# A transformer block on eight cores: where the third normalisation is done, and the order of work at a step's boundary

### Which function is being tuned?

```python
h1 = _ln(x, n1_g, n1_b)
x = _attn(h1, h1, q1, k1, v1, o1_w, o1_b, heads) + x         # 20 heads of 16
h2 = _ln(x, n2_g, n2_b)
x = _attn(h2, context, q2, k2, v2, o2_w, o2_b, heads) + x
h3 = _ln(x, n3_g, n3_b)
proj = h3 @ ff_w1 + ff_b1                                    # 320 -> 2560
a, g = jnp.split(proj, 2, axis=-1)
ff = a * jax.nn.gelu(g, approximate=False) @ ff_w2 + ff_b2   # 1280 -> 320
return ff + x
```

### What does the change do?

It has these parts.

- The third normalisation of an element (statistics, normalised rows, six transposes, split) is done in the next step's attention; the last elements, and the draining steps, keep it among the FF tiles. It is a plain (x - mean) * rstd.
- Its gain is multiplied into the FF weight when that is scaled, and its bias goes through 60 small products (3 for each of 20 columns) into the FF bias, once, in step -1.
- The slots of the score ring at the step's boundary are given by hand; VectorE does the split of the next element's first transposes one block later.
- The cross maxima begin in block 1 rather than 3, one a block from block 2 to 5.
- The context's transposes move from the cross scores to block 3 of the self scores, into an attention-output bank.
- The three bf16 parts of the reciprocals are made in four instructions instead of five, behind the reciprocal itself: one cast and three subtractions, two of which stand side by side.
- The first normalisation of element i+2 is done among tiles 5 and 6, not 8 and 9; the residual's copy of x has a load of its own.

```diff
-        MAX2_AT = {3: (0, 1), 4: (2, 3), 5: (4, 5), 6: (6, 7)}
+        MAX2_AT = {1: (0, 1), 2: (2,), 3: (3,), 4: (4,), 5: (5,), 6: (6, 7)}
...
-        MT_AT, TR2_AT = 8, 9
+        MT_AT, TR2_AT, TR3_AT = 8, 8, 3
...
-                turn = [(("mt", 0), QKV, mt_row[0], 1)] if key == MT_AT else []
+                turn = [(("mt", 0), QKV, mt_row[0], 1, 0)] if key == MT_AT else []
...
+            for g in range(NG):
+                units += [(("st2", g), CROSS, exp_done[1], g + 1)]
+                if g == TR3_AT and SELF in on:
+                    units += [(("tr", 2), FFN, tr_lo[2], 1)]
...
                 if m == TR2_AT:
-                    units += [(("tr", 2), CROSS, tr_lo[2], 1)]
-                    units += [(("st", 0), QKV, exp_done[0], 1)]
+                    if QKV not in on:
+                        units += [(("late", 2), CROSS, tr_lo[2], 1)]
+                    units += [(("st", 0), QKV, exp_done[0], 1, 1)]
...
     # ScalarE: scaling W1, and the attention
-                nc.scalar.activation(raw_w1(c), raw_w1(c), ACT.Copy, scale=sc[:, S_W1:S_W1 + 1]).then_inc(w1_scaled.sem, 1)
+                for s in range(3):
+                    last = nc.scalar.activation(raw_w1(c)[:, s], raw_w1(c)[:, s], ACT.Copy, scale=gs[:, 2, s:s + 1])
+                last.then_inc(w1_scaled.sem, 1)
...
                 for T in range(NT):
+                    if T == MT2_AT and CROSS in on:
+                        max_row(1, i - 1, ps_f2[1])
                     if SELF in on and T:
                         exps1(T, i, tab["st", T][0])
-                    if T == MT2_AT and CROSS in on:
-                        max_row(1, i - 1, ps_f2[1])
                 for g in range(NG):
                     if CROSS in on:
                         exps2(g, i - 1, tab["st2", g][0], on)
+                    if g == TR3_AT and FFN in on and SELF in on:
+                        tr_hi_part(2, i - 2, flat[tab["tr", 2][0]])
...
     # TensorE: the new bias products, in step -1
+            def bias_w1(m):
...
+                for s in range(3):
+                    k = P if s < 2 else 64
+                    last = mm(ps_b1[:, m:m + 1], raw_w1(m // 2)[0:k, s, (m % 2) * P:(m % 2 + 1) * P], gb[0:k, 5, s:s + 1],
+                              start=(s == 0), stop=(s == 2))
...
                 for n in range(NT):
                     maxima1(n, 0, take(tab, ("max", n), -1))
+                    for m in range(2 * n, 2 * n + 2):
+                        last = bias_w1(m)
+                last.then_inc(pro_pe.sem, 1)
...
     # TensorE: the attention
+                    if SELF in on and T == CTX_AT:
+                        ctx_turn(i, take_pv(0, 1, i, on, bank_of))
                     if SELF in on and T % 2 and T > 1:
                         values1(T // 2 - 1, i, take_pv(0, T // 2 - 1, i, on, bank_of))
...
-                    if g == CTX_AT and SELF in on:
-                        ctx_turn(i, on)
+                    if g == TR3_AT and FFN in on and SELF in on:
+                        transposes(2, i - 2, flat[take(tab, ("tr", 2), i)])
...
                     pairs_maxima(m)
-                    if m == TR2_AT and CROSS in on:
-                        transposes(2, i - 1, flat[take(tab, ("tr", 2), i)])
+                    if m == TR2_AT and QKV not in on and CROSS in on:
+                        transposes(2, i - 1, flat[take(tab, ("late", 2), i)])
...
     # VectorE: the attention
                 for T in range(NT):
-                    if QKV in on and T == 0:
+                    if QKV in on and CROSS not in on and T == 0:
                         tr_lo_part(0, i + 1, ps_t0)
...
+                    if QKV in on and CROSS in on and T == 1:
+                        tr_lo_part(0, i + 1, ps_t0)
...
+                    if SELF in on and T == CTX_AT:
+                        ct_parts(i, pv_bank(0, 1))
...
+                if SELF in on and FFN in on:
+                    layer_norm(2, i - 2)
                 if SELF in on:
                     out_copy(0, NG - 1, i, pv_bank(0, NG - 1))
...
-                    if g == CTX_AT and SELF in on:
-                        ct_parts(i)
+                    if g == TR3_AT + 1 and FFN in on and SELF in on:
+                        tr_lo_part(2, i - 2, flat[tab["tr", 2][0]])
                     if g >= 1 and CROSS in on:
                         out_copy(1, g - 1, i - 1, pv_bank(1, g - 1))
+                    if g == 1 and FFN in on and SELF in on:
+                        normalise(2, i - 2, i)
...
     # VectorE: the reciprocal, and the tiles
-                for k in range(3):
-                    dve.wait_ge(rec_done[a].sem, rec_done[a].at(e, 2 * k + 1))
-                    V.tensor_copy(rec_part[a][:, k, :], rec[a][:]).then_inc(rec_done[a].sem, 1)
-                    if k < 2:
-                        dve.wait_ge(rec_done[a].sem, rec_done[a].at(e, 2 * k + 2))
-                        V.tensor_tensor(rec[a][:], rec[a][:], rec_part[a][:, k, :],
-                                        ALU.subtract).then_inc(rec_done[a].sem, 1)
+                dve.wait_ge(rec_done[a].sem, rec_done[a].at(e, 1))
+                V.tensor_copy(hi, rec[a][:]).then_inc(rec_done[a].sem, 1)
+                dve.wait_ge(rec_done[a].sem, rec_done[a].at(e, 2))
+                V.tensor_tensor(mid, rec[a][:], hi, ALU.subtract).then_inc(rec_done[a].sem, 1)
+                V.tensor_tensor(rec[a][:], rec[a][:], hi, ALU.subtract).then_inc(rec_done[a].sem, 1)
+                dve.wait_ge(rec_done[a].sem, rec_done[a].at(e, 4))
+                V.tensor_tensor(lo, rec[a][:], mid, ALU.subtract).then_inc(rec_done[a].sem, 1)
...
-                    if m == 5 and CROSS in on:
-                        centre3(i - 1, i)
-                    if m == 8 and CROSS in on:
-                        normalise3(i - 1)
-                    if m == 8 and NORM1 in on:
-                        layer_norm(0, i + 2)
-                    if m == 9 and NORM1 in on:
+                    if m == 6 and NORM1 in on:
                         normalise(0, i + 2, i)
-                    if m == TR2_AT and CROSS in on:
-                        tr_lo_part(2, i - 1, flat[tab["tr", 2][0]])
+                    if m == 6 and QKV not in on and CROSS in on:
+                        normalise(2, i - 1, i, "late")
```

More of the change, by code:

```diff
@@ L157, in xattn_block @@
         ps_pv, ps_t0 = ps_ff1, ps[:, 4:6, :].rearrange("p a b -> p (a b)")
-        (S_QKV, S_Q2, S_KV2, S_CTX, S_O1, S_O2, S_W1, S_H3, E1, E2, D1, D2, D3, T0) = range(14)
-        x_loaded, c_loaded = Event("x_loaded", 16), Event("c_loaded", 16)
+        (S_QKV, S_Q2, S_KV2, S_CTX, S_O1, S_O2, S_W1, E1, E2, D1, D2, D3, T0) = range(13)
+        x_loaded, xb_loaded, c_loaded = (Event(n, 16) for n in ("x_loaded", "xb_loaded", "c_loaded"))
         ln_stat = [Event(f"ln_stat{k}", 3) for k in range(3)]
@@ L183, in xattn_block @@
         den_spread = [Event(f"den_spread{a}", 16) for a in range(2)]
-        rec_done = [Event(f"rec_done{a}", 6) for a in range(2)]
+        rec_done = [Event(f"rec_done{a}", 5) for a in range(2)]
         rb_done = [Event(f"rb_done{a}", 1) for a in range(2)]
@@ L375, in xattn_block, with xhat_uses @@
                 (raw_o2, wo2_h, wo2_l, S_O2)]
-        XHAT = [(1, SELF, tr_done[1], 1), (2, CROSS, tr_done[2], 1)]
+        def xhat_uses(on):
+            uses = [(2, FFN, tr_done[2], 1), (1, SELF, tr_done[1], 1)] if SELF in on else []
+            if QKV not in on:
+                uses += [("late", CROSS, tr_done[2], 1)]
+            return uses
         block = ctx.enter_context(nc.Block())
@@ L403, in load_x, with load_xb @@
                 sp.wait_ge(ln_done[0].sem, ln_done[0].at(e - 1))
-                sp.wait_ge(xb_done[0].sem, xb_done[0].at(e - 1))
                 sp.dma_start(x_in[:], t["x"][e]).then_inc(x_loaded.sem, 16)
+            def load_xb(e):
+                sp.wait_ge(resid[0].sem, resid[0].at(e - 1))
+                sp.dma_start(xb1[:], t["x"][e]).then_inc(xb_loaded.sem, 16)
             def load_ctx(e):
@@ L469, in step @@
                     load_ctx(i)
-                if i == 0:
-                    sp.wait_ge(attn_lo.sem, attn_lo.at(0))
-                    sp.dma_start(rows3, t["rows3"]).then_inc(rows3_loaded.sem, 16)
+                if NORM1 in on and FFN in on:
+                    load_x(i + 2)
                 if LAST in on:
@@ L489, in step @@
                     spread_k2(i)
-                if NORM1 in on:
+                if NORM1 in on and FFN not in on:
                     load_x(i + 2)
+                if SELF in on and QKV in on:
+                    load_xb(i + 1)
                 if i == 0:
@@ L504, in _ @@
             sp.dma_start(sel[:], t["c_sel"]).then_inc(sel_loaded.sem, 16)
+            load_xb(0)
             sp.wait_ge(filled.sem, filled.at(0))
@@ L560, in add_bias @@
                     pool.wait_ge(resid[k - 1].sem, resid[k - 1].at(e))
-                if k < 2:
+                if k == 1:
```

(101 more changed lines are left out.)

57 lines of the change are left out of this document (20 added, 37 removed).

### What does the profiler show before the change?

The page is one execution under the profiler, slowest core; times in us unless marked ns, Lnnn a source line. Parts: engine busy times, 40 slices in busy tenths (PEclk is TensorE's granted clock), DMA queues, the critical chain, the costliest instruction groups (busy, mean ns, idle before and its releaser), DMA issues.

```text
span 733.4 us, 17096 instructions; the slowest of 8 cores (719.1 to 733.4 us)
## 1 busy us (share of the span) xinstructions
PE 606.0 (83%) x5754; PEld 424.8 (58%) x5754; DVE 475.9 (65%) x1016; ACT 309.2 (42%) x449; POOL 185.4 (25%) x189
## 2 busy tenths in 40 slices
PE   6655766866489997999799979997999888977887
PEld 6422433444246774678467745775577546865776
DVE  3977775577747795678667866787679545542511
ACT  0254323623465336523662365335623562335232
POOL 4035032005301431133103410432033104320322
PEclk9955857987769998999899989998999799999979
DMA  8840211050104010401041103210320021001000
GB/s 245 286 140 24 66 21 44 9 105 22 32 2 100 11 51 20 96 16 47 23 89 21 46 24 77 35 47 24 68 43 29 24 38 20 28 20 24 1 20 18
DMA packets 35891, 37.69 MB, mean 51 GB/s; under 512 B 10728, under 2 KB 31760, under 8 KB 35296
## 3 DMA queue, kind: packets, MB, share of 16 engines
q1 hardware_dynamic: 33408, 26.94, 15.4%
q10 hardware_dynamic: 2400, 9.67, 4.1%
HBM read 14.21 MB, written 2.62 MB: 23 GB/s over the span
## 4 chain that ended last, share of the span: by engine, by line
PE 63%; DVE 14%; issue 9%; ACT 6%; DMA 4%; POOL 1%; SPq 1%; ACTq 1%; DVEq 1%; POOLq 0%
PE ps L1066 35%; PE ps L1292 7%; PE ps L1195 6%; DVE m_q L1838 3%; PE ps L1158 3%; DMA o_raw<-in_q 2%; PE ps L1117 2%; PE ps L1139 2%; PE ps L1059 2%; ACT probs L824 2%; PE ps L1207 2%; PE ps L1169 2%; DVE rec L1862 1%; DVE rec_part L1859 1%; DVE m_q L1847 1%
## 5 line engine op out<-in xcount | busy, mean ns | idle before, releaser
L1066 PE MATMUL ps<-ah,w 128*128 128x256 f16 x960 | 158.4, 279 | 3.9 <-DVE ah L1763 2.3
L593 POOL TENSOR_TENSOR ff_l<-ff_g,ff_h 128x256 fp32r<-128x256 f32 x80 | 60.7, 758 | 316.7 <-ACT ff_h L860 316.5
L824 ACT ACTIVATE probs<-ps,sc 128x1024 f32<-128x1024 f32 x80 | 85.7, 1111 | 61.9 <-PE ps L1158 58.0
L1066 PEld LDWEIGHTS ps<-ah,w 128*128 128x128 f16 x960 | 95.8, 100 | 27.0 <-issue 13.0
L1838 DVE TENSOR_REDUCE m_q<-ps 128x4 f32<-128x1024 f32 x80 | 94.8, 1216 | 9.8 <-PE ps L1117 9.4
L1066 PE MATMUL ps<-al,w 128*128 128x256 f16 x320 | 89.3, 279 | 0.0
L850 ACT ACTIVATE ff_g<-ps,cvec,sc 128x256 f32<-128x256 f32 x80 | 45.0, 563 | 99.2 <-PE ps L1066 93.7
L1889 DVE SCALAR_TENSOR_TENSOR ff_g<-ps,cvec,ff_g 128x256 f32<-128x256 f32 x80 | 38.5, 481 | 57.1 <-ACT ff_g L850 54.5
L860 ACT ACTIVATE ff_h<-ff_g 128x256 fp32r<-128x256 f32 x80 | 33.3, 416 | 98.5 <-DVE ff_g L1889 91.6
L1292 PE MATMUL ps<-w_h,ff_h 128*128 128x320 f32 x160 | 56.1, 351 | 10.5 <-POOL ff_l L593 10.5
L1798 DVE COPY o_raw<-ps 128x256 f32<-128x256 f32 x80 | 33.2, 421 | 43.2 <-PE ps L1195 28.5
(11 more groups left out here) (179 smaller groups left out, 1237.5 us busy)
## 6 DMA issues: line engine op xcount, KB each, us to landing
w<-in_w ACTq DMA_DIRECT2D x3, 1152.0 KB, 24.4
o_c<-o_raw SPq DMA_DIRECT2D x16, 192.0 KB, 3.7
x_in<-in_x SPq DMA_DIRECT2D x8, 320.0 KB, 2.9
out<-late SPq DMA_DIRECT2D x8, 320.0 KB, 2.2
q<-qk_h SPq DMA_DIRECT2D x16, 128.0 KB, 2.7
o_c<-o_raw SPq DMA_DIRECT2D x16, 128.0 KB, 3.7
q<-q_h SPq DMA_DIRECT2D x16, 128.0 KB, 2.1
k<-qk_h SPq DMA_DIRECT2D x14, 128.0 KB, 2.1
```

The lines of the kernel that those rows point to most:

```text
L593: nc.gpsimd.tensor_tensor(ff_l[:, m % 2], ff_g[:, m % 2], ff_h[:, m % 2].bitcast(f32), ALU.subtract).then_inc(ffl_done.sem, 1)
L824: nc.scalar.activation(probs[:, T % NP, :], flat[s][:, :], ACT.Exp, scale=sc[:, E1:E1 + 1]).then_inc(exp_done[0].sem, 1)
L1066: last = mm(dst, lhs, rhs, start=(n == 0), stop=(n == len(pairs) - 1))
```

### What were the times without the change?

| | before |
|---|---|
| median of 2 runs (lowest, highest) | 732.94 us (730.88, 735.0) |
| the profiled execution's own time | 734.98 us |
| its span, slowest core (all cores) | 733.4 us (719.1 to 733.4) |
| mean granted clock, slowest core (all cores) | 0.887 (0.887 to 0.918) |
| TensorE (PE) busy | 606.0 us, 83% |
| VectorE (DVE) busy | 475.9 us, 65% |
| ScalarE (ACT) busy | 309.2 us, 42% |
| GpSimd (POOL) busy | 185.4 us, 25% |
| chain of waits, by engine | PE 63%, DVE 14%, issue 9%, ACT 6%, DMA 4% |

### What was predicted before the run?

The prediction took TensorE to bound the steady step; 2.6 us in each of six steady steps (16 us) plus about 3 us in the two before, less 4 us for the prologue's products, gave 15 us net: 718 us, range 701 to 733.

### Did it help?

The edit saved 0.61% of the run time.

| | before | after |
|---|---|---|
| median (lowest, highest) of the timed runs | 733.66 us (727.11, 785.93), 42 runs | 729.86 us (723.59, 790.56), 43 runs |
| profiled execution: its own time, its span | 734.98, 733.4 us | 732.46, 730.9 us |
| spans of the eight cores | 719.1 to 733.4 us | 719.2 to 730.9 us |
| steady step, mean of 8 cores | 74.2 us | 72.6 us |

The ratio is 0.9939, with a 95% interval of 0.9923 to 0.9955: 4.5 us faster, where 15 were forecast. The high ends are of executions in which the cores of a die ran at a lower clock; the ratio leaves these out.

A forecast was written before the change was run, and what follows sets the result against it.

The forecast's parts named there:

- the charge of 4 us for these products: Prologue: 60 one-column fp32 products, 0.12 us a load at about half the clock, some 14 us beside maxima; 4 us charged.
- The gain of the steady steps: Six steady steps: 2.6 us less TensorE time in each, 16 us in all.
- The three terms: Steady step: 1.5 us from the boundary, 0.7 from the context turn, 0.4 from the reciprocal split.
- The boundary between two steps: Between steps, ScalarE's order limits: without the 0.79 us copy and six transposes, about 1.5 of 3.0 us come back.
- The context turn and the reciprocal: Attention: the context turn's wait returns 0.7 us a step, dropping one instruction of the reciprocal split 0.4.
- such a delay: Rival, attention: the moved third normalisation delays VectorE's copies and ScalarE's exponentials 1 to 2 us a step; about 735 us.
- The gain of the first steps: The two steps before the steady ones: about 3 us gained.
- the low clock behind the boundary: Behind the boundary, clock 0.62 for 9.1 us: a shorter bubble might keep it full, worth up to 3.5 us a step.

### Why was the prediction wrong?

**What decided the outcome.** The change gained about 20 us and paid 15 of them back for work that it added ahead of the first step. Folding the third normalisation's bias into the FF bias takes 60 one-column fp32 products in step -1. Left out, the changed kernel took 713.59 us instead of 729.86; added to the kernel before, they made it 11.4 us slower. They lengthened step -1 by 20 us and cost 15 at the end.

**The step that failed: the charge of 4 us for these products.** The prediction took 0.12 us a weight load from a row of six transposes at full clock, doubled it for the low clock of the prologue, and so had 14 us of work for 60 products; 10 of these it held hidden in TensorE's gaps beside the score maxima. Two things in that were off, and a third came out right without a ground.
- The number of instructions was half of what it is. A transpose is one instruction; a plain fp32 product is two. The page of the kernel after has 120 more TensorE instructions than that of the kernel before, for 60 products. The Trainium skill ("FP8 and Floating Point Precision", section TensorE Precision Notes) states that a true fp32 product takes four passes through the array; the trace shows two instructions for each product, and not how many passes one of them makes.
- The price of one instruction came out right: 0.24 us forecast (0.12 doubled), 0.245 measured (11 of them in 2.69 us of the chain of waits, at a granted clock of 0.50). So the work was about 29 us and not 14; TensorE's busy time in this stretch rose by 26 (38.31 us with the products, 12.20 without). That a row of another kind gave the right price is luck. The kernel before had rows of the same kind, its own one-column bias products, L1010, whose loads and products have these times in its trace (min/median/max ns; 27 products, 54 of each instruction; the granted clock reads 1.00 there, which the last section comes back to):

```profile
L1010 PEld LDWEIGHTS ps<-vecs,probs x54: 175/288/333, 5.6 to 16.5; 128*128 128x128 f32 x24, 64*128 64x128 f32 x12, 128*64 128x64 f32 x12, 64*64 64x64 f32 x6
L1010 PE MATMUL ps<-vecs,probs x54: 242/352/373, 5.6 to 16.6; 128*128 128x1 f32 x24, 64*128 64x1 f32 x12, 128*64 128x1 f32 x12, 64*64 64x1 f32 x6
```

- The gaps were too small to hide it. A reduction on VectorE takes 1.23 us; the products of one maximum and the 12 new instructions behind them take TensorE 3.35 us (2.69 + 0.66 in the chain). Ten of them are 33.5 us against 12.3. The difference, 21.2 us, is about what step -1 lost: its row of maxima comes 20.7 us later (79.1 against 58.4 us).

**The gain of the steady steps, forecast as 2.6 us each and 16 in all.** It was 1.6 us a step on the mean of the cores (74.2 to 72.6, 6.4 us over four steps). The three terms came about as the size of waits and were wrong as a sum.
- The boundary between two steps was put at 1.5 us. TensorE's idle time there, in the 5.7 us around the load of the exponential table, fell from 3.0 to 1.6 us on core 0, and on the mean of the cores too. The ground given for it, ScalarE's 0.79 us copy of the third normalisation's transposes, does not account for it: with the third normalisation back among the FF tiles that copy stands at the boundary again, and TensorE is idle there for 1.6 us all the same. Which other part of the change shortens the idle time was not isolated.
- The context turn and the reciprocal were put at 1.1 us together. Both waits are gone (2.9 and 2.6 us in four steps before). But the new order of the attention made new waits on VectorE: 3.9 us in four steps for the low part of the third normalisation's transposes ahead of the FF tiles, 3.1 for the low part of the next first normalisation's ahead of the context turn, 2.3 for the read of the FF output ahead of the first cross maximum, which now comes early. These 9.3 us are more than the 5.5 that were won. The prediction named such a delay, but as a rival and not in the sum.
- The part that carried the gain was not in the sum at all: the cross maxima that begin in block 1 and come one a block. With them put back to two a block from block 3 on, the changed kernel took 735.53 us, and its steady step was 73.9 us; with a mean granted clock of 1.00 its step took 73.29 us, as long as that of the kernel before (73.16).
- With the third normalisation put back among the FF tiles the whole was only 1.6 us longer by the ratios, an amount within its interval, and the steady step, at the same granted clock, was no longer than the changed kernel's.

**The gain of the first steps, forecast as 3 us.** Without the products the changed kernel reaches step 2's tiles 8.9 us earlier than the kernel before (220.1 against 229.0 us), 7.9 of them behind the end of step 0, where the first element's third normalisation used to be. What of the change makes the 7.9 us was not tried.

**The clock.** The prediction held it open that the low clock behind the boundary might go, worth up to 3.5 us a step, and stretched the range downwards for it. It had read core 0, the one core of the kernel before on which all four boundaries from step 2 to 6 are followed by a clock of 0.62. In part the clock did come back. This is the mean length in us of a steady step by its mean granted clock, with the number of steps out of 32 (four on each of eight cores; three of the changed kernel's lie between these levels):

| granted clock of the step | before | after | after, third normalisation back among the tiles | after, cross maxima back in pairs |
|---|---|---|---|---|
| 1.00 | 73.16 (10) | 71.91 (19) | none | 73.29 (8) |
| 0.98 | 74.23 (8) | 73.35 (6) | 72.95 (16) | 74.08 (22) |
| 0.95 | 74.97 (14) | 74.44 (4) | 74.05 (16) | 74.59 (2) |

At the same clock the change shortened a step by 1.25 us at 1.00, 0.88 at 0.98 and 0.53 at 0.95, and 19 steps instead of 10 ran at full clock. With the counts of the kernel before and the times of the kernel after the mean step would be 73.4 us: by this estimate about half of the 1.6 us is the order of work and half the clock. On core 0 the low clock went: 0.62 over 9.1 us before, 1.00 after. On core 7, the slowest of the kernel after, it did not:

```profile
core 7: us, PE busy (x) PEld busy (x) DVE busy (x) ACT busy (x) POOL busy (x), PEclk, DMA share, GB/s
...
424.98:430.00 5.02, 2.98 (x36) 2.13 (x33) 1.66 (x3) 4.53 (x6) 0.72 (x1) 1.00 0.42 139
430.00:440.00 10.00, 8.48 (x89) 4.53 (x90) 6.25 (x14) 5.56 (x7) 1.53 (x1) 0.66 0.01 2
```

So steady steps took 71.9 us on two cores and up to 73.5 on the slowest, and the slowest sets the time. The steps of the kernel before were 73.9 to 75.1 by core.

**The sum, as measured on the mean of the cores.** First steps -8.9, products +16.2, four steady steps -6.4, from step 6 to the end -2.5 (199.6 us before, 197.1 after): -1.6 us in the profiled executions. The timed runs, which count the slowest core, say -4.5. The forecast had 3 + 16 us of gain and 4 of cost, 15 us to the good. Against it the products cost 12 us more and the steps from 2 on gained 7 us less, and the first steps gained 6 us more than they were given, which hid a part of the error. Its range ended at 733 us and so held the time, but the size was three times too large, and the prologue's price made more of the error than the steady step did.

### What carries over to other kernels?

Price a new instruction from a row of the same form and type, count how many instructions one call becomes, and take its time from the stage where it will stand, at that stage's clock. One-time work that replaces a small cost per step has to be set against the number of steps: here the bias's share of the fold cost 15 us once, and the whole change gained 1.6 us a steady step. When a transfer of work removes a wait, follow the queue of the engine that now has it: the wait often comes back under another name a few rows further down, as 9.3 us of new waits did here for 5.5 us of old ones. Read a step on more than one core, and compare steps of the same granted clock before a gain is put down to the order of work.

### What did the hardware show that was not expected?

- TensorE's clock stayed low while TensorE never stopped. In the 22.7 us from 57.2 to 79.9 us on core 5 its records leave no gap (22.70 us busy), most of it loads of fp32 weights with one-column products, and the granted clock is 0.50, the 1.2 GHz level, throughout. The Trainium skill ("TensorE: Matmul & The Clock Gate", Part 1: The HAM clock gate) states that the throttled level is the default and that sustained activity releases it. In this stretch it stayed throttled.
- The same steady code took a different clock on different cores of one execution (1.00 on core 0 and 0.66 on core 7 at the same place of the step), while with the third normalisation among the tiles all eight cores agreed within 0.07 us a step (73.47 to 73.54 us). What sets this was not found.
- The granted clock that the profile shows for the start of an execution does not fit the durations there. In the kernel before it reads 1.00 up to 34 us. But on core 0 the loads for six transposes at 17.30 us took 1.14 us together, against 0.72 in a steady step; fp16 loads took 0.15 us each up to 28.11 us and 0.10 from 29.12 us on, and their products of 256 columns followed one another every 0.21 us before and every 0.11 after. The loads of the one-column bias products of that stretch, L1010, took up to 333 ns, as those of the new products did at a granted clock of 0.50 (332 ns median). So L1010 is no row for full clock, whatever the column says; whether the clock or something else slowed the engine there was not separated.

```profile
17.30 1.14 PEld L1059 LDWEIGHTS ps<-vecs,xhat 128*128 128x128 f32 x6 [0.42 <-issue]
28.11 0.15 PEld L1066 LDWEIGHTS ps<-ah,wqkv_l 128*128 128x128 f16 x1
29.12 0.10 PEld L1066 LDWEIGHTS ps<-ah,wqkv_h 128*128 128x128 f16 x1 [0.86 <-issue]
```
